# Mask and row maximum ahead of turned remainders, row sums and residual additions on VectorE

**Profile.** One profiled execution on the slowest core, in us unless ns is written; L12 is line 12 of the kernel. 1 busy time (PEld: TensorE's weight loads), 2 busy tenths in 40 slices (PEclk: granted clock), 3 DMA queues, 4 the chain that ended last, 5 costly groups with the idle time before them and its releaser, 6 DMA issues. The chain is left out here.

```text
span 1657.8 us, 28491 instructions
## 1 busy us (share of the span) xinstructions
PE 1624.9 (98%) x8164; PEld 1360.0 (82%) x8164; DVE 1099.7 (66%) x2483; ACT 732.6 (44%) x1439; POOL 586.5 (35%) x510
## 2 busy tenths in 40 slices
PE   8999999999999999999999999999999999999997
PEld 6888888888888888888878888888888888888876
DVE  5555454554566656665576787887887777887775
ACT  5554444454444444444324344344344344344343
POOL 0000000000000000000037677677777777777773
PEclk9999999999999999999999999999999999999999
DMA  7655555555556665666856666656666656666651
GB/s 291 221 198 188 186 191 179 189 202 189 206 188 222 206 212 179 219 219 212 297 205 198 206 197 198 211 191 198 206 196 200 213 190 199 211 191 199 205 183 53
DMA packets 195520, 333.33 MB, mean 201 GB/s; under 512 B 21520, under 2 KB 117264, under 8 KB 194576
## 3 DMA queue, kind: packets, MB, share of 16 engines
q1 hardware_dynamic: 188704, 317.02, 58.0%
q10 hardware_dynamic: 6768, 15.73, 2.5%
HBM read 272.11 MB, written 60.56 MB: 201 GB/s over the span
## 5 line engine op out<-in xcount | busy, mean ns | idle before, releaser
L436 DVE TENSOR_TENSOR adj_parts<-adj_raw,adj_parts 128x512 fp32r<-128x512 f32 x512 | 349.7, 691 | 315.4 <-ACT adj_parts L297 314.7
L297 ACT ACTIVATE adj_parts<-adj_raw 128x512 fp32r<-128x512 f32 x512 | 320.7, 631 | 392.8 <-PE aggP L574 389.5
L968 POOL TENSOR_TENSOR pm<-pm,adj 128x512 f32<-128x512 f32 x252 | 336.7, 1349 | 89.5 <-ACT pm L1054 80.1
L285 POOL TENSOR_TENSOR rstd<-veps,neg_half 128x1 f32<-128x1 f32 x32 | 18.0, 562 | 816.4 <-DVE veps L524 816.4
L973 POOL TENSOR_TENSOR flip_parts<-flip_raw,flip_parts 128x512 fp32r<-128x512 f32 x155 | 206.7, 1333 | 133.0 <-ACT flip_parts L1060 131.3
L1153 DVE CUSTOM_DVE_ANT_0 pm<-scoreP,bias 128x512 f32<-128x512 f32 x256 | 175.9, 687 | 100.3 <-PE scoreP L1261 92.2
L1054 ACT ACTIVATE pm<-pm,nmax 128x512 f32<-128x512 f32 x256 | 182.3, 713 | 110.5 <-DVE nmax L1162 110.5
L1276 PE MATMUL accP<-node_x,flip_parts 128*128 128x512 f32 x620 | 230.6, 406 | 0.0
L572 PE MATMUL aggP<-adj_parts,node_x 128*128 128x512 f32 x512 | 201.4, 393 | 7.7 <-DVE adj_parts L436 7.7
L1259 PE MATMUL scoreP<-node_h,q 128*128 128x512 f32 x512 | 204.5, 399 | 1.7 <-PEq L69 1.7
L572 PE MATMUL aggP<-adj_parts,node_h 128*128 128x512 f32 x512 | 202.2, 395 | 0.0
(11 more groups left out here) (180 smaller groups left out, 2654.3 us busy)
## 6 DMA issues: line engine op xcount, KB each, us to landing
adj_raw<-adjT SPq DMA_DIRECT2D x256, 512.0 KB, 3.4
adj<-adjN SPq DMA_DIRECT2D x128, 512.0 KB, 3.6
zd<-adj SPq DMA_DIRECT2D x155, 256.0 KB, 2.2
flip_raw<-zd SPq DMA_DIRECT2D x620, 64.0 KB, 2.1
x1T<-src_parts ACTq DMA_DIRECT2D x7, 1024.0 KB, 8.6
node_h<-x1T SPq DMA_DIRECT2D x14, 512.0 KB, 6.3
src_raw<-xT SPq DMA_DIRECT2D x8, 512.0 KB, 4.7
h1T<-outT ACTq DMA_DIRECT2D x8, 512.0 KB, 3.3
```

The costliest lines, as they stand in the source:

```text
L297: return nc.scalar.activation(out, value, ACT.Copy)
L436: return nc.vector.tensor_tensor(out, value, high.bitcast(F32), ALU.subtract)
L968: return nc.gpsimd.tensor_tensor(pm[:, slot(a), :], pm[:, slot(a), :], adj[:, a, :], ALU.mult)
```

**Starting point.**

| what | value |
|---|---|
| median of 3 runs | 1658.88 us (1658.59 to 1660.43) |
| the profiled execution | 1659.66 us, span 1657.8 us |
| TensorE busy | 1624.9 us, 98% |
| VectorE busy | 1099.7 us, 66% |
| ScalarE busy | 732.6 us, 44% |
| GpSimd busy | 586.5 us, 35% |
| granted TensorE clock | 0.999 of full |

**Task.**

```python
S = adj + eye(4096)
h = x @ W
scores = h @ U @ h.T
scores = where(S > 0, scores, -inf)
att = softmax(scores, axis=-1)
x = layernorm(x + (S * att * (S > 0)) @ h)
```

**Change tried.** In each step of VectorE's program the remainder of a turned chunk, the row sums and the addition to the residual rows move from ahead of the mask and maximum to behind them; the transpose of a chunk that goes through DRAM stays ahead. The remainder stands before the next step's bias, the row sums and additions behind it. The program after the last step is not changed.

```diff
-            def turning(k, s):
+            def turned_low(k, s):
                 if of_pe(s, 9) and live(k, s, 9):
                     dve.wait_ge(turned_hi, nth_turn(k, s, 9) + 1)
                     low(turned[:, LO, :], turnP[:, :], turned[:, HI, :].bitcast(F32)).then_inc(turned_lo, 1)
+
+            def turning(k, s):
                 if not of_pe(s, DMA_FLIP) and live(k, s, DMA_FLIP):
...
             def step(k, s):
                 turning(k, s)
-                if s % NC == 0 and of_tile(k, s, 2):
-                    row_sums(2 * k + s // NC - 2, s // NC)
-                if s % NC == 7 and of_tile(k, s, 2):
-                    n, r = 2 * k + s // NC - 2, s // NC
-                    dve.wait_ge(x1_in[r], 16 * k)
-                    dve.wait_ge(pe_av_done, len(TURNED) * (n + 1))
-                    add_rows(n, r)
                 if live(k, s, 0):
...
                         nc.vector.tensor_scalar_mul(nmax[:, u, :], mrow[:, u, :], -1.0).then_inc(nmax_ready, 1)
+                turned_low(k, s)
                 if live(k, s, -1):
                     mask_bias(k, s, 1)
+                if s % NC == 0 and of_tile(k, s, 2):
+                    row_sums(2 * k + s // NC - 2, s // NC)
+                if s % NC == 7 and of_tile(k, s, 2):
+                    n, r = 2 * k + s // NC - 2, s // NC
+                    dve.wait_ge(x1_in[r], 16 * k)
+                    dve.wait_ge(pe_av_done, len(TURNED) * (n + 1))
+                    add_rows(n, r)
```

**Predicted.** The prediction took TensorE to set the time in the attention stage. Stalls of 2 x (1.5 + 0.7) + 0.85 + 1.6 = 6.9 us a pair, over 15.5 pairs about 105 us, led to 1760 us, range 1722 to 1790.

**After the run.** The edit cost 7.9% of the run time.

The changed kernel takes 1790.06 us (median of 4 runs, 1786.1 to 1794.2), the kernel before 1659.17 us in its 4 runs beside it. The ratio is 1.0788, 95% interval 1.0761 to 1.0815: 131 us slower. The profiled execution of the changed kernel has a span of 1792.2 us and a mean granted TensorE clock of 0.982, where it was 0.999.

A forecast was written before the change was run, and what follows sets the result against it.

The forecast's parts named there:

- The direction and the mechanism of the stalls: Attention stage: transpose and mask ahead of VectorE's subtraction make TensorE wait for the remainder; slower given 0.95.
- 1.5 us at steps 1 and 9: Stall from transpose, mask and row sums, about 1.7 us, against a remainder ending 0.19 us before TensorE's values start.
- 0.7 at 4 and 12: Stall of about 0.7 us at step 4, if its slack is that of step 7; counted twice a pair.
- 0.85 at 7: Stall at step 7: 1.6 us of transpose and mask with row maximum, against a slack of 0.75 us.
- 1.6 more at step 15: At step 15 the query product is missing and the slack used up, so the stall grows by the full 1.6 us.
- the slack of step 7: Subtraction done at 1248.78 us, TensorE's values start at 1249.53: 0.75 us to spare in the kernel before.
- The 0.60 us that it took for the transpose: Start-to-start time of the transpose to `adj`, now ahead of the subtraction; part of the 1.6 us at step 7.
- stalls do not relieve each other: VectorE already waits at the mask for the turning, so its lateness at each subtraction is this chain's length.
- The gain was small: Earlier row maximum and earlier bounce through DRAM; TensorE waits for neither by more than a few microseconds in all.
- 15.5 pairs lose about 105 us: Sum of the attention stalls: 6.9 us for each pair of tiles, over 15.5 pairs.
- The rival: Mask runs in VectorE's idle time, subtraction no later, earlier maximum saves small waits: 1652 us; faster given 0.02.

**Why the prediction was right or wrong.**

The main cause of the measured outcome is the place of one VectorE operation, the subtraction that makes the remainder of a turned chunk. Put behind the transpose, the mask and the row maximum, it comes 1.6 us later at the end of a tile, and TensorE, which multiplies with it next, stalls: 6.53 us more in each pair of tiles. With that operation alone put back at the head of the step, and all the rest of the change kept, the kernel took 1658.44 us against 1659.05 us of the kernel before and 1790.06 us of the changed one.

- The direction and the mechanism of the stalls were right. The prediction said that TensorE sets the time, that it needs the remainder one step after it has turned the chunk, and that transpose and mask (with the row maximum at the end of a tile) would now come ahead of it. TensorE's wait for the remainder went from 11.3 us to 106.0 us over the whole kernel. In all 93 turnings of the loop the remainder ran in its new place, behind the mask; at one step 15 its input had been there for 2 us (ScalarE's copy of the chunk started at 1285.03 us and took 0.60 us, the remainder started at 1287.63). The Trainium skill states in "PSUM — Partial Sum Buffer", section "Engine vs sequencer instructions", that VectorE's queue is strictly first in, first out; this trace agrees.
- The stalls were sized well. Expected were 1.5 us at steps 1 and 9, 0.7 at 4 and 12, 0.85 at 7, and 1.6 more at step 15, 6.9 us a pair of tiles; measured were 1.59 and 1.45, 0.45 and 0.47, 0.94, and 1.63 more, in all 6.53 us more than before. For step 4 the prediction had taken over the slack of step 7, and came out 0.2 us too high. The 0.60 us that it took for the transpose was the distance from the remainder's start to the transpose's; in the changed kernel the transpose measured 0.64 us from its start to the mask's (1285.99 to 1286.63).
- That stalls do not relieve each other was right: VectorE idles longer at the mask that waits for the turning. The profile puts that wait down partly to the turning and partly to the scores, and the two rows rose from 58.7 and 92.2 us to 92.4 and 202.8 us; in all 65 waits of the second row in the changed kernel the scores had ended about 0.5 us before the mask started and the turning about 0.05 us before, so it is the turning that ended them. So each subtraction is late by the length of the chain behind that point. With the two residual additions also ahead of the remainder, 0.88 us more of chain made the two stalls at the end of a tile 0.88 and 0.87 us longer, and the kernel took 1818.65 us.
- The gain was small, as said: the wait for GpSimd's weights fell from 4.9 to 0.9 us. With the remainder back in place it was cancelled by the row sums, which then stood ahead of it and delayed TensorE by 0.1 to 0.2 us a tile.
- The size was too small. Forecast were 1760 us, 101 us more; measured were 131 us more, 1790.06 us, at the very top of the range (1722 to 1790) and strictly 0.06 us above it; the range was set without a term for the clock, so that it just about holds the time is luck. The step that failed is the sum "15.5 pairs lose about 105 us": it counts stalls alone and leaves TensorE's clock where it was, a term put at nothing without a reason. (The forecast of 1760 is besides a few microseconds under its own sum, 1659 + 105 = 1764.) Once in each pair, behind the stall of 2.13 us, the granted clock fell from 1.00 to 0.50, that is from 2.4 to 1.2 GHz, for about 3 us. With that one stall taken away (its remainder put back first, the other five left behind the mask) the kernel took 1743.92 us and showed no such stretch between 900 and 1600 us; 46 us came back where the stall accounts for 25, so the clock had cost about 21 us. With that stall alone in its pair, two neighbouring pairs of the same kernel took 51.44 us without and 52.95 us with the half clock, 1.5 us for one such stretch. Another 0.1 us behind most stalls, about 0.5 us a pair or 8 us in all, is the second product after a stall, which starts 0.34 us after the first instead of 0.23. The growth of 8.14 us in the period of a pair is these three parts (6.1 of stalls net of the wait for GpSimd, about 1.5 of clock, 0.5), and 15.5 periods make 126 us; the last 5 us lie outside the pairs counted and were not taken apart.
- The rival, that the mask runs in time in which VectorE idled and the subtraction comes no later, did not happen. VectorE's idle time lies ahead of the mask that waits for the turning; the subtraction belongs to the work behind it, where there is none.

The Trainium skill, in "TensorE: Matmul & The Clock Gate", section "What's actually happening", says that the throttled state is the default and activity releases it, with 1.2 and 2.4 GHz as the two states. The windows agree on the levels (0.50 and 1.00). That the clock follows activity fits the run without the long stall (no half clock between 900 and 1600 us), but the same 2.13 us stall as the only long one brought the half clock in 2 pairs of 13 (once behind a stall of 2.37 us), and the kernel then took 1688.94 us; the length of one stall is not the whole condition, and what the rest is stays open.

**What to carry to other kernels.**

On an engine with idle time, what counts is not how busy it is but how much of its program stands between the event that it waits for and the result that the bottleneck waits for next. Before moving an operation back, take the slack of its consumer from the timeline at every place in the loop body (here 0.2, 0.75 and none) and compare it with the length of what goes ahead. When a change adds stalls to a stage that TensorE bounds, look at the granted clock as well: here it added a fifth to the loss of the stalls.

**What was not expected of the hardware.**

- A TensorE that was busy for nine tenths of the time was granted half its clock for about 3 us behind a pause of 2.13 us, once in every pair of tiles. In the kernel with the 2.13 us pause taken away, 8% idle in pauses of up to 1.9 us, it was not throttled once in the 700 us between 900 and 1600 us. No limit lies there, though: in the changed kernel one pause of 1.96 us, at 919.57 us, was followed by half the clock.
- The same pause of 2.13 us, alone in its pair of tiles, was followed by half the clock in only 2 of 13 cases between 900 and 1600 us, and in one of these two the pause was 2.37 us long; with pauses of 3.01 us (3.25 in the first pair), the residual additions standing in front of the mask as well, half the clock came in all 12 pairs, and in five of them it began within the pause and lasted about twice as long.
